# A two-layer gated cross-attention kernel: the bias of layer 0 taken by TensorE, the meeting of the engines removed, and the weight turns of the sparse head placed anew

**Trace summary.** How to read it: one execution, slowest core, us unless ns; L and a number is a source line. 1 busy time by engine, 2 the same in 40 slices (tenths; PEclk the granted TensorE clock), 3 DMA queues, 4 the chain that set the end, 5 groups by cost and what they waited for, 6 DMA issues and landing times.

```text
span 691.1 us, 18144 instructions
## 1 busy us (share of the span) xinstructions
PE 634.1 (92%) x6335; PEld 493.3 (71%) x6335; DVE 587.3 (85%) x1813; ACT 540.4 (78%) x1914; POOL 185.8 (27%) x214
## 2 busy tenths in 40 slices
PE   3886999976798999999999999999999999999977
PEld 2874888754575777676777777776767777777746
DVE  5894767795789999999999999999999999989673
ACT  5557366476488988988888989889888989898845
POOL 3441028302121322224041313222240413131211
PEclk9899999997799999999999999999999999999999
DMA  6653052000000000000000000000000000000000
GB/s 158 156 124 112 2 161 84 1 2 1 1 2 1 3 5 0 4 0 3 4 0 4 0 4 0 4 0 4 4 0 4 0 4 0 4 0 5 5 1 9
DMA packets 13637, 15.11 MB, mean 22 GB/s; under 512 B 2178, under 2 KB 10779, under 8 KB 13348
## 3 DMA queue, kind: packets, MB, share of 16 engines
q1 hardware_dynamic: 11716, 14.16, 7.8%
q10 hardware_dynamic: 1888, 0.53, 0.3%
HBM read 13.64 MB, written 1.05 MB: 21 GB/s over the span
## 4 chain that ended last, share of the span: by engine, by line
PE 77%; DVE 8%; ACT 6%; issue 5%; DMA 1%; POOL 1%; ACTq 0%; POOLq 0%; DVEq 0%
PE bank L1830 8%; PE bank L1798 7%; PE bank L1787 6%; PE bank L1661 5%; PE bank L1662 5%; PE bank L1663 5%; PE bank L1714 5%; PE bank L1816 5%; PE bank L1728 4%; PE bank L1735 4%; PE bank L1721 4%; PE bank L1697 2%; PE bank L1748 2%; PE bank L1564 2%; PE bank L1707 2%
## 5 line engine op out<-in xcount | busy, mean ns | idle before, releaser
L516 POOL TENSOR_TENSOR merge_region<-merge_region,late_region 128x512 f32<-128x512 f32 x64 | 71.7, 1120 | 106.4 <-DVE late_region L1236 106.4
L716 ACT ACTIVATE merge_region<-bank,late_region 128x128 f32<-128x128 f32 x256 | 89.8, 391 | 0.1
L765 ACT ACTIVATE early_region<-bank,late_region 128x64 f32<-128x64 f32 x256 | 76.5, 336 | 0.1
L531 POOL TENSOR_TENSOR early_region<-early_region,late_region 128x512 f32<-128x512 f32 x32 | 34.4, 1076 | 148.9 <-DVE late_region L1345 148.9
L1830 PEld LDWEIGHTS bank<-expert_region,early_region 128*128 128x128 f32 x512 | 62.9, 192 | 4.7 <-ACT early_region L783 0.9
L1830 PE MATMUL bank<-expert_region,early_region 128*128 128x128 f32 x512 | 64.0, 275 | 0.4 <-ACT early_region L783 0.4
L1798 PE MATMUL bank<-expert_region,w1n 128*128 128x512 f32 x128 | 63.8, 603 | 0.0
L449 POOL TENSOR_TENSOR late_region<-late_region,minus_half 128x1 f32<-128x1 f32 (+1 forms) x40 | 26.2, 654 | 135.5 <-DVE late_region L1169 117.6
L716 ACT ACTIVATION_READ_ACCUMULATOR merge_region<-bank,late_region 128x1 f32 x256 | 59.3, 232 | 0.0
L765 ACT ACTIVATION_READ_ACCUMULATOR early_region<-bank,late_region 128x1 f32 x256 | 58.9, 230 | 0.0
L1721 PEld LDWEIGHTS bank<-ident,merge_region 128*128 128x128 f32 x256 | 32.2, 143 | 31.4 <-issue 24.2
(11 more groups left out here) (326 smaller groups left out, 1884.3 us busy)
## 6 DMA issues: line engine op xcount, KB each, us to landing
expert_region<-in_L_ffn_TW SPq DMA_DIRECT2D x4, 1024.0 KB
x_all<-in_x SPq DMA_DIRECT2D x4, 256.0 KB, 6.3
expert_region<-in_L_ffn_w_out SPq DMA_DIRECT2D x1, 1024.0 KB, 15.2
out_x<-w1n SPq DMA_DIRECT2D x16, 64.0 KB, 1.5
early_region<-in_ctx SPq DMA_DIRECT2D x2, 256.0 KB, 10.3
early_region<-in_ctx ACTq DMA_DIRECT2D x2, 256.0 KB, 9.5
wq<-in_L_xattn_Wq SPq DMA_DIRECT2D x1, 512.0 KB
wk<-in_L_xattn_Wk SPq DMA_DIRECT2D x1, 512.0 KB
```

The source lines that it names most:

```text
L516: nc.gpsimd.tensor_tensor(part, part, rinv[:, 4 * j:4 * j + 4].unsqueeze(2).to_broadcast([P, 4, S]), ALU.mult).then_inc(t["x_pn"].sem, 1)
L716: ins = nc.scalar.activation(Pm[:, 4 * j + h, :], bank[S_BANK[j]][:, h * S:(h + 1) * S], ACT.Exp, bias=nmx[:, 4 * j + h:4 * j + h + 1], ac ...
L765: ins = nc.scalar.activation(P2[:, g, at], bank[T_BANK[g]][:, at], ACT.Exp, bias=nm2[:, g, h:h + 1], accum_out=den[:, g, h:h + 1])
```

**Starting point.**

| | before |
|---|---|
| median of 3 runs | 692.91 us |
| profiled execution, its own time | 693.13 us |
| its span | 691.1 us |
| busy share PE / DVE / ACT / POOL | 92% / 85% / 78% / 27% |
| mean granted TensorE clock | 0.972 |

**Computes.**

```python
x = x + tanh(g_xattn[0]) * L0_xattn(layernorm(x), ctx, w_sim, b_sim, W_qv, b_qv)
x = x + tanh(g_ffn[0])   * L0_ffn(layernorm(x), gate, W1, b1, W2, b2, TW1, Tb1, TW2, Tb2)
x = x + tanh(g_xattn[1]) * L1_xattn(layernorm(x), ctx, Wq, Wk, Wv, scale_q, scale_k, Wo, bo)
x = x + tanh(g_ffn[1])   * L1_ffn(layernorm(x), w_qr, w_kvr, w_q, w_kv, w_out, null_kv, null_token)

# L0_xattn: softmax attention over ctx, then
hcq = concatenate([hc, hq_hat, hc * hq_hat, hc * hc_hat], -1) @ W_qv + b_qv
# L0_ffn: weights mixed per batch
g = mean_s(relu(x @ gate_w1.T + gate_b1) @ gate_w2.T + gate_b2)
mW1, mW2 = W1 + einsum(g, TW1), W2 + einsum(g, TW2)
out = gelu(x @ mW1.T + mb1) @ mW2.T + mb2
# L1_ffn: 4 groups choose 128 queries and 64 key-values each, 8 heads and one null key-value per head
q, (k, v) = queries @ w_q.T, key_values @ w_kv.T
o = softmax(q @ [nk, k].T * DH ** -0.5) @ [nv, v] @ w_out.T * q_scores
```

**Modification.** Layer 0's bias is no longer multiplied by the gate and added to the tokens by GpSimd; one matmul per group puts it into the PSUM bank of the projection. The meeting is gone, and TensorE waits for the four `hsum` groups and the turned gate weights instead. The context loads on ScalarE's queue are issued before the small ones, and the lists of the first part are in a new order. The small weights are turned as the updates begin. The scales of the head weights are worked out between the last updates. The key products are turned before the output weight, and the last four value products and all null weights are evicted in step -1.

```diff
-            load(bqv, b_qv.partition_broadcast(P), ld_sim)
+            load(bqv[0:1, :], b_qv.rearrange("(u d) -> u d", u=1), ld_out)
 ...
-            def shifted(g):
-                ...
-                nc.gpsimd.tensor_tensor(w.x, w.x, shift.unsqueeze(1).to_broadcast([P, GB, D]), ALU.add)\
-                    .then_inc(a["a_shift"].sem, 1)
 ...
+                mm(by_batch(w.bank[1]), ones_row, bqv[0:1, :].unsqueeze(1).to_broadcast([1, GB, D]), start=True, stop=False)
 ...
-            def meet(eng):
-                eng.drain().then_inc(phase.sem, 1)
-                eng.wait_ge(phase.sem, 5)
 ...
+            pe.wait_ge(a["a_hsum"].sem, B // GB)
+            pe.wait_ge(prep_ev.sem, 4)
 ...
  # VectorE, updates
+            kept_small()
             for b in range(B - NS):
                 add_ffn(b, b % NS)
 ...
+            column(3, wo_nat.rearrange("p g f -> p (g f)"))
             add_ffn(B - NS, 0)
-            column(3, wo_nat.rearrange("p g f -> p (g f)"))
-            for s in range(1, NS):
-                add_ffn(B - NS + s, s)
+            spread_weights()
+            add_ffn(B - NS + 1, 1)
+            add_ffn(B - NS + 2, 2)
+            weight_scales()
+            add_ffn(B - NS + 3, 3)
 ...
  # VectorE, step
+                if at(i, -1):
+                    kept(16, 17, 18)
 ...
+                if at(i, -1):
+                    kept_null_blocks()
 ...
                 if at(i, -2):
-                    spread_weights()
 ...
+                if at(i, -2):
+                    kept(0, 1, 2, 3, 4, 5, 6, 7)
 ...
-                if at(i, -2):
-                    weight_scales(), kept(4, 5, 6, 7)
 ...
-                    kept(16, 17, 18, 19)
                 go(roots, i + 2, 0)
-                if at(i, -2):
-                    kept_small()
 ...
  # TensorE, step
+                if at(i, -1):
+                    turn_value_parts()
+                    turn_key_parts()
                 go(x_weights, i + 1, 3)
 ...
-                    turn(0), turn(1), turn(2), turn(3), spread_max_weights(), turn_pair(4), turn_pair(6), pe.wait_ge(scales_up.sem, 2)
+                    pe.wait_ge(scales_up.sem, 2)
+                    turn_pair(0)
+                    turn_pair(2)
                 go(key, i + 2, 0)
 ...
+                if at(i, -2):
+                    turn_pair(4)
+                    turn_pair(6)
+                    turn(8)
+                    turn(9)
+                    turn(10)
+                    turn(11)
                 go(x_turn, i + 2)
 ...
-                    turn_pair(12), turn_pair(14), turn_pair(16), turn_pair(18), turn_small(), turn_key_parts(), turn_value_parts()
+                    turn_pair(14)
+                    turn_pair(16)
                 go(value, i + 2, 0)
                 go(gate, i + 1)
+                if at(i, -2):
+                    turn_pair(18)
```

More of the change, by code:

```diff
@@ L188, in flamingo_two_layers @@
         scalars = carve(late_region)
-        shift = scalars(D)
+        ones_row = scalars(D)[0:1, :]
         for i, w in enumerate(flows):
@@ L261, in flamingo_two_layers @@
         ld_sim = signal("ld_sim")
+        ld_out = signal("ld_out")
         ld_l0 = signal("ld_l0")
@@ L273, in flamingo_two_layers @@
         prep_ev_act = signal("prep_ev_act")
+        small_ps = signal("small_ps")
         spread_ready = signal("spread_ready")
@@ L353, in prep_to @@
         def prep_to(n, part):
-            product, m = (wqk, n - G) if n < 3 * G else (wvo, n - 3 * G)
+            product, m = (wqk, n) if n < 2 * G else (wvo, n - 3 * G)
             return product[:, part, 4 * m:4 * m + 4, :]
         def prep_col(n):
-            return slice(0, 1) if n < 3 * G else slice(1, 2)
+            return slice(0, 1) if n < 2 * G else slice(1, 2)
+        small_bank = bank[6][:, 0:P]
         x1_out = bank[1][:, 0:S]
@@ L438, in _ @@
             nc.gpsimd.memset(minus_half[:, :], -0.5).then_inc(zeros.sem, 1)
-            pool.wait_ge(zeros.sem, 4)
+            nc.gpsimd.memset(ones_row, 1.0).then_inc(zeros.sem, 1)
+            pool.wait_ge(zeros.sem, 5)
             nc.gpsimd.memset(nvd[:, :], 0.0).then_inc(zeros.sem, 1)
@@ L483, in product_feature @@
                 nc.gpsimd.tensor_tensor(w.feat3, w.hcT, w.hqT, ALU.mult).then_inc(a["a_f3"].sem, 1)
[L485 to L489, removed]
+            root_in(0), root_in(1), root_in(2), root_in(3), row_weights(0), row_weights(1), row_weights(2)
+            product_feature(0), row_weights(3), product_feature(1), product_feature(2), product_feature(3)
+            root_out(0), root_out(1), root_out(2), root_out(3)
             for n in range(SPLITS):
@@ L560, in _ @@
             load(gates_raw[:, 2:4], g_ffn.partition_broadcast(P), ld_const)
+            c_in = ctx_1024.rearrange("b s d -> s b d")
+            for w in flows[0:2]:
+                load(c_all[:, w.group, :], c_in[:, w.group, :], ld_c[flows.index(w)])
             act.dma_start(wsim[:, :], w_sim.rearrange("(c d) -> d c", c=3), allow_slow_non_contiguous=True)\
@@ L636, in gate_hidden @@
                 for q in range(GB):
[L637 to L648, removed]
+                    ins = nc.scalar.activation(w.relu[:, q, :], w.bank[1][:, q * S:(q + 1) * S], ACT.Relu, bias=gb1[:, 0:1],
+                                               accum_out=hsum[:, GB * g + q:GB * g + q + 1])
+                ins.then_inc(a["a_hsum"].sem, 1)
+            squared_in(0), squared_in(1), squared_in(2), context_turned(0), squared_in(3), context_turned(1)
+            turned_in(0), turned_in(1), context_turned(2), turned_in(2), exp_rows(0), turned_in(3), exp_rows(1)
+            context_turned(3), exp_batch(0), exp_rows(2), weights_turned(0), exp_rows(3), weights_turned(1)
+            attended(0), exp_batch(1), exp_batch(2), exp_batch(3), attended(1), weights_turned(2)
+            weights_turned(3), attended(2), attended(3), squared_out(0), squared_out(1), squared_out(2)
+            turned_out(0), turned_out(1), gate_weights_turned(), squared_out(3), up_weights_turned()
+            gate_hidden(0), turned_out(2), gate_hidden(1), down_weights_turned(), turned_out(3), gate_hidden(2)
+            gate_hidden(3)
             for n in range(MIX):
@@ L679, in kept @@
                     act.wait_ge(prep_ps.sem, 4 + n)
-                    if n < G:
-                        ins = nc.scalar.copy(woT[:, 4 * n:4 * n + 4, :], prep_from(n))
+                    if 2 * G <= n < 3 * G:
+                        ins = nc.scalar.copy(woT[:, 4 * (n - 2 * G):4 * (n - 2 * G) + 4, :], prep_from(n))
                     else:
@@ L797, in step @@
                 go(chosen, i)
+                if at(i, -1):
+                    kept(19)
                 go(x_exp, i + 1, 3)
@@ L810, in step @@
                 if at(i, -2):
-                    kept(0, 1, 2, 3, 4, 5, 6, 7)
+                    kept(0, 1, 2, 3)
                 go(squares, i + 2, 1, 0)
@@ L816, in step @@
                 go(f_turned, i - 1, 1)
+                if at(i, -2):
+                    kept(4, 5, 6, 7, 8, 9, 10, 11)
                 go(x_turn, i + 2)
-                if at(i, -2):
-                    kept(8, 9, 10, 11)
                 go(squares, i + 2, 1, 1)
@@ L835, in step @@
                 if at(i, -2):
-                    kept(14, 15, 16, 17, 18, 19)
+                    kept(14, 15, 16)
                 go(values, i + 2, 0)
+                if at(i, -2):
+                    kept(17, 18)
                 go(queries, i + 2, 1)
@@ L926, in weigh @@
                 w = flows[g]
-                dve.wait_ge(ld_sim.sem, 16 * 4)
+                dve.wait_ge(ld_sim.sem, 32)
                 dve.wait_ge(a["a_hcT"].sem, g + 1)
@@ L966, in mean_weights @@
                 w = flows[g]
+                if g == 0:
+                    dve.wait_ge(ld_out.sem, 32)
                 for q in range(GB):
@@ L986, in _ @@
             total(0), mean_in(0), total(1), mean_in(1), total(2), variance_in(0), mean_in(2), variance_in(1)
[L987 to L996, removed]
+            total(3), norm_in(0), mean_in(3), variance_in(2), norm_in(1), norm_in(2), variance_in(3), weigh(0)
+            weigh(1), norm_in(3), weigh(2), row_max(0), row_max(1), spread_max(0), spread_max(1)
+            inverse_sums(0), weigh(3), batch_max(0), inverse_sums(1), batch_max(1), row_max(2), spread_max(2)
+            row_max(3), mean_product(0), batch_max(2), spread_max(3), inverse_sums(2), mean_token(0)
+            batch_max(3), mean_weights(0), mean_product(1), inverse_sums(3), mean_token(1), mean_product(2)
+            mean_weights(1), mean_token(2), residual(0), mean_weights(2), mean_out(0), mean_product(3)
+            mean_token(3), residual(1), mean_weights(3), mean_out(1), variance_out(0), residual(2)
+            variance_out(1), norm_out(0), mean_out(2), norm_out(1), residual(3), variance_out(2), mean_out(3)
+            norm_out(2), variance_out(3), norm_out(3)
             dve.wait_ge(m["m_g_ps"].sem, 1)
@@ L1072, in column, with spread_weights @@
```

(147 more changed lines are left out.)

41 lines of the change are left out of this document (9 added, 32 removed).

**Forecast.** TensorE was taken to bound most of the span, but step -2 to alternate between VectorE's splits and TensorE's waiting turns; 5 - 1 + 1.2 + 2.5 = 7.7 us off 692.9 us gave 685.2 us, between 680.5 and 689.5 us.

**Effect.** Faster: a run takes 0.64% less time than it did.

The changed kernel takes 689.86 us (median of 8 runs, 688.78 to 692.11), the kernel before 693.41 us on the same chip (median of 8). The ratio is 0.9936 with a 95% interval of 0.992 to 0.9953, a gain of 4.4 us (3.3 to 5.5 us: 693.41 times one less the ratio); the two medians themselves lie 3.6 us apart. The forecast started from 692.91 us. With the ratio that gives 688.5 us, inside the forecast range of 680.5 to 689.5 us and 3.3 us above the 685.2 us forecast; the median of 689.86 us as it stands is 0.36 us above the top, on a series in which the kernel before was 0.5 us slower too.

The account below looks back on a forecast made before the run.

Parts of the forecast that it names:

- The head starts its splits sooner, with four splits, the small evictions and the null weights moved away: Steps -2 and -1: 3.3 + 2.7 + 1.4 = 7.4 us, less 1.5 us and about 1 us in step -1; net 5 us.
- The small turns, the spread matmul and the scale chain in the updates: Updates: these come into a full stretch, so about 1 us is lost.
- The meeting of the engines: First part: the drain before the meeting, 1.17 us on the chain, goes; counted as 1.2 us gained.
- The rest of the first part: First part: GpSimd's additions go, bias matmuls come in, earlier context loads, new lists; 2.5 us gained, the least certain term.
- The sum: Whole kernel: 5 - 1 + 1.2 + 2.5 = 7.7 us gained, from 692.9 to 685.2 us.
- The strongest way to the other side: Step -2 and first part: new lists make engines wait in order, 696 us; slower by over 0.5% given 0.03.

Follow-up runs that it names:

- the later series: The changed kernel again, with no edit, beside the experiments' kernels and the kernel before (694.63 us) on one chip: 689.81 us, ratio 0.9921.

**Why the forecast had the right way and was too large.**

The main cause of the gain is the new place of the weight turns in steps -2 and -1, the two pipeline steps before the sparse head starts, and the main cause of its small size is a new stall at the start of the updates, in which the first feed-forward is added to the batches. On one chip, in medians: the kernel before took 694.63 us; with the changes of the first part alone 692.24 us; with the whole change but the three small turns moved to the end of the updates 686.69 us; with the small turns at the start of the updates, as the change has them, 689.81 us. So the first part gives 2.4 us, the head together with the scale chain that moved into the updates gives 5.6 us, and the place of the small turns takes 3.1 us back. ("Turns" are transposes by TensorE, which VectorE then evicts, that is copies out of PSUM.)

- **The head starts its splits sooner, with four splits, the small evictions and the null weights moved away: forecast 5 us over both steps.** Right in sum, by two misses that partly cancel. The earlier start came as forecast: the first split (VectorE's low part of a weight product) starts 2.1 us after the last update (143.02 less 140.95 us) for 5.6 us before, 3.5 us sooner against 3.3 us forecast. But from the last update to the first score matmuls the stretch went only from 29.0 to 24.1 us, a gain of 4.9 us where I had counted 5.9 us, so the work moved away gave 1.4 us and not 2.6 us. Step -1 was forecast to lose 1 us and gained 0.9 us. The 64 null matmuls stand there between TensorE's waits and take 2.2 us (1.08 us for 32), for 3.6 us before behind the wait of 4.18 us, where the clock was 0.50 (156 to 160 us). Three of the four moved splits run in what was VectorE's wait for the first scores (4.12 us before, 2.73 us now). What makes step -1 shorter than before no run shows.

- **The small turns, the spread matmul and the scale chain in the updates: forecast 1 us lost.** This is the step that failed. I priced the new instructions by their own length and not by the moment at which they stand, nor by what GpSimd does beside them. The small evictions stand on VectorE ahead of the first residual update, and the fifth up-projection (TensorE's first matmuls for the fifth batch) waits for copies that come right behind that update. The updates, from the fourth up-projection to the last residual update, grew from 38.0 us to 44.3 and 45.5 us in two traces. With only the small turns moved to the end they took 39.1 us, with the scale chain (the small VectorE operations that give the scales of the head weights) and the spread matmul (which brings the weights' maxima together for it) still in place: those two cost 1.1 us, about what I had forecast for all of it.

- **How 2 us of evictions become 5 to 6 us.** In the kernel before, the copies for the fifth up-projection end 1.5 us before it starts (98.79 and 100.30 us), so there was that much slack. Counted from the start of the fourth up-projection they end 3.7 us later in the changed kernel (4.77 us for 1.10 us). The evictions are 2.0 us of that, of which 0.8 us is GpSimd's split beside them: they take 1.2 us where none runs. The rest comes from the next copies, which fall under GpSimd's splits: the copy of 9x128 elements takes 1.03 us for 0.20 us, the one of 128x512 takes 1.35 us for 0.62 us. So TensorE idles 2.14 us. By this count, an estimate from the traces, the evictions at their own length would have fitted into the slack; no run takes GpSimd's splits away alone. TensorE is then granted the lower of its two levels, 1.2 GHz (0.50 in windows of 1 us from 103 to 109 us in the first trace, and from 100 to 110 us in the second). An update takes up to 4.45 us there for 2.61 us. By the starts of the up-projections the wait and the low clock cost 5.2 us in one trace and 6.4 us in the other. With the 1.1 us of the spread matmul and the scale chain that is the whole of what the updates lost. With the small turns late the clock is 1.00 from 90 to 130 us. The slow copies alone do no harm: from the second update on the kernel before has them too (101.38 us, 1.03 us long), and its TensorE waits at most 0.4 us there.

  The Trainium skill, page "SBUF — State Buffer", section "Who interferes with whom", says that VectorE and GpSimd share one pair of ports, which one instruction holds to its end, and that a copy on VectorE can be of the kind that needs it. The trace agrees: the small copy (100.31 us, 1.03 us long) lies under a GpSimd instruction of 1.18 us that began at 100.09 us, and takes 0.19 us where none runs.

- **The meeting of the engines: forecast 1.2 us.** This step failed too, though it is small. The chain of the kernel before shows 1.17 us of ScalarE's drain instruction before the gate matmul (from 65.80 us), but ScalarE was still at work on its last gate activations in that time. First the kernel before, then the changed one:

```profile
66.40 0.44 ACT L637 ACTIVATE merge_region<-bank,gb 128x128 f32<-128x128 f32 x1
66.65 0.28 ACT L637 ACTIVATION_READ_ACCUMULATOR merge_region<-bank,gb 128x1 f32 x1
67.01 0.21 PE L1536 MATMUL bank<-hsum,gw2T 128*8 128x16 f32 x2 [1.70 <-ACTq L318]
```

```profile
65.71 0.46 ACT L619 ACTIVATE merge_region<-bank,gb 128x128 f32<-128x128 f32 x1
65.96 0.29 ACT L619 ACTIVATION_READ_ACCUMULATOR merge_region<-bank,gb 128x1 f32 x1
66.31 0.21 PE L1536 MATMUL bank<-hsum,gw2T 128*8 128x16 f32 x2 [1.68 <-ACT merge_region L619]
```

  From the start of the last gate activation to the gate matmul it is 0.61 us with the meeting and 0.60 us without it, and TensorE waits 1.70 and 1.68 us. So the meeting cost next to nothing. A drain that stands in the chain is not a cost when the work that it drains would be waited for anyway.

- **The rest of the first part: forecast 2.5 us.** Changed alone, the whole first part gave 2.6 us (1.6 to 3.8 us), and with the meeting at nothing all of it lies in the new lists, the earlier loads and the bias together. No run tells these apart, so the forecast's own least certain term came out by size and not by a shown cause. I had put each bias matmul at some 0.6 us; in the traces each is two instructions of 0.59 to 0.69 us, 1.12 us together. Yet leaving out the four moved the median by 0.65 us, which the spread of the runs doesn't resolve.

- **The sum.** Forecast 7.7 us; measured 4.4 us by the ratio (3.3 to 5.5 us) and 3.6 us by the medians, and in the later series 5.5 us (4.2 to 6.8 us) and 4.8 us. With the small turns late the gain is 8.0 us (6.2 to 9.9 us), close to the forecast sum. That closeness is in part luck: the meeting gave 0 us for 1.2 us and the head about 0.8 us more than forecast.

- **The strongest way to the other side** was that the head's lists make engines wait for one another. It came only in small: the token turn stands 8.72 us after the last update (149.67 less 140.95 us) for 5.45 us before (141.17 less 135.72 us), 3.3 us later, and VectorE idles 0.81 us for it.

**What to carry to other kernels.**

Price moved work by what waits behind it at its new place, and by what runs beside it there: here a slack of 1.5 us stood against a delay of 3.7 us, though VectorE had idle time later on. Small evictions go where their engine waits anyway, here beside the last updates. Before you count a drain or a barrier in the chain as a cost, look whether its engine was still at work under it. When a stretch gets longer by more than the new instructions explain, look at the granted clock behind the first new wait of TensorE, and at copies on VectorE that now run beside GpSimd.

**What the runs showed of the hardware that was not expected.**

- A wait of 2.14 us on TensorE near 100 us was followed by a granted clock of 0.50 in three traces of three (the changed kernel twice, and without the bias matmuls), and the clock stayed at 1.00 there in the three kernels in which VectorE was on time. A shorter wait was followed by matmuls at half pace in some executions only: behind the one of 1.37 or 1.38 us before the first projection they took 0.63 us for 0.39 us in the first trace of the changed kernel and with the small turns late, and 0.39 us in its second trace. The 2.14 us wait repeats to 0.01 us between executions, the length of the slow stretch doesn't: it cost 5.2 us in one trace and 6.4 us in the other, by the starts of the up-projections.
- The same program had its gate matmul at 66.31 us and at 61.63 us. The windows of the slower trace give a clock of 1.00 from 20 to 22 us, although only 12 matmuls ran there for 22 in the other:

```profile
20.00:22.00 2.00, 2.00 (x12) 2.00 (x11) 0.68 (x1) 0.00 (x0) 0.00 (x0) 1.00 0.02 8
```

```profile
20.00:22.00 2.00, 2.00 (x22) 2.00 (x20) 1.73 (x6) 1.78 (x9) 0.00 (x0) 1.00 0.00 1
```

The same 16 matmuls took 3.76 us and 2.03 us; why isn't known. So here the mean time of one matmul is a better witness of TensorE's pace than the clock column, and a first part that differs by some us between two traces may differ by no change at all.
